# Four small PSUM drains of a decoder's cross attention move from VectorE to ScalarE, between two exponentials

## The chip, the core and the metric

The kernel runs on one core of one Trainium2 chip. The metric is the device time of one execution in microseconds (us).

## What is computed

One decoder layer on x (16 sequences of 256 rows of 128) with a context of 1601 rows of 64 for each sequence: a gated state-space block, then cross attention with 16 heads of 8, then eight experts of which each row takes one, with a layer norm behind each. The change lies in the cross attention:

```python
qh = (q @ Wq + bq).reshape(B, LQ, HEADS, D_K).transpose(0, 2, 1, 3)
kh = (k @ Wk + bk).reshape(B, LKV, HEADS, D_K).transpose(0, 2, 1, 3)
vh = (v @ Wv + bv).reshape(B, LKV, HEADS, D_K).transpose(0, 2, 1, 3)
scores = jnp.einsum('bhqd,bhkd->bhqk', qh, kh) * scale
attn = jax.nn.softmax(scores, axis=-1)
out = jnp.einsum('bhqk,bhkd->bhqd', attn, vh)
concat = out.transpose(0, 2, 1, 3).reshape(B, LQ, D_MODEL)
return concat @ Wo + bo
```

All is float32. Here B is 16, LQ 256, LKV 1601.

## The kernel before, in words

The kernel has three stages one after the other: the state-space stage (with the keys and values of the context), the attention stage (`attention_stage`, lines 1217 to 1849), and the experts. The attention stage loops over the 16 sequences (batches). One pass has 52 steps: 4 groups of 4 heads, and in each 13 tiles of 128 context rows (the last one of 65). Each engine has its own hand-written program, and they meet only at semaphores.

**TensorE** (lines 1598 to 1623) does in step s, in this order: the scores of the step in two halves (`ps_s`, L1609), one or more pairs of *units* (L1565), at some steps a *round*, and the product of the exponentials of step s-2 with the values (`attend`, L1577). In an even step there may be a second pair of units behind the product, and in an odd step the round comes last. A unit computes scores of a coming group once more, in the other layout, so that VectorE can find each row's maximum, which is put into the score product as one more row. The order of the units is worked out once by `units_at`, and runs 46 units ahead of the loop.

**Rounds** are the small products and transposes of the work around the attention. The table `ROUNDS` (lines 1134 to 1136) gives each its step: the last heads' normalisation at 3, the concatenation of the heads at 5, the output product at 7, the next batch's x turned at 8, maxima turned at 9, the q projection at 11, and so on, with the second turn of x at 33. Units and rounds share two PSUM banks (`ps_m`) in strict turns, the *ring*: TensorE may write a bank only when what stood in it two places earlier has been read. `emptied` (L1311) gives the semaphore for that: `reduced` for a unit pair and `bank_free` for a round. A round also waits for the round before it.

**VectorE** (lines 1830 to 1846) reads the ring in the same order: it reduces a unit pair to its maxima (`reduce`, L1719), and reads out a round (`drain`, L1725), which for four kinds is a plain copy or a copy with a bias: x (L1734), q (L1736), turn (L1738) and concat (L1740). Behind the pair of steps it does one small part of the layer norm (`end_batch`, L1770): part 4 gives the variance `a_ve` (L1791) at step 10, parts 5 and 6 are tiny products of 128x2 (L1796, L1798).

**ScalarE** (lines 1666 to 1680) does the two exponentials of each step (L1674), copies the heads' outputs (L1655), and behind step 11 takes the root of the variance (`root`, L1657), for which it waits for `a_ve`. The scores lie in three half-banks in turn, so that TensorE may write step s+1 once the first half of step s has been read.

**GpSimd** (L1472 on) waits in each batch for q (L1476: `bank_free` at the q round), then splits keys and q of the next batch into two parts with four instructions (`split`: L1443 twice, L1446 twice; the keys come first and third), all in SBUF. SyncE then copies the parts to `stack`.

These are the lines of the ring:

```python
if kt == 0:
    pe.wait_ge(S["row_in"], b * (ROW_IN * G4) + ROW_IN * (g + 1))
pe.wait_ge(S["exps"], released(b, HALVES, 2 * step + 1))
```

```python
pool.wait_ge(S["bank_free"], round_of(b, "q", 0))
split(b * 4 + 4)
```

Of the kernel before, what the change touches and what calls it, by code (L numbers as in the profile page):

```python
# [7 lines left out]
ALU = mybir.AluOpType  # L8
ACT = mybir.ActivationFunctionType
# [3 lines left out]
NB, L, D = 16, 256, 128  # L13
# [1092 lines left out]
def in_turn(eng, pairs, pair):  # L1106
# [5 lines left out]
    for j in range(pairs - 3, pairs):  # L1112
# [5 lines left out]
LK, DC = 1601, 64  # L1118
# [15 lines left out]
ROUNDS = {3: ("norm", 3), 5: ("concat", 0), 7: ("out", 0), 8: ("x", 0), 9: ("max", 1), 11: ("q", 0), 16: ("norm", 0),  # L1134
          22: ("max", 2), 29: ("norm", 1), 33: ("turn", 0), 35: ("max", 3), 38: ("logit", 0), 43: ("norm", 2), 45: ("rank", 0),
          48: ("max", 4)}
CHOOSE_AT, SLOT_AT = 38, 44
ORDER = [ROUNDS[s] for s in sorted(ROUNDS)]


def first_round(kind, n):

    return FIRST_ROUNDS.index((kind, n)) + 1


def round_of(b, kind, n):

    return b * len(ORDER) + len(FIRST_ROUNDS) + ORDER.index((kind, n)) + 1
# [12 lines left out]
def attended(s):  # L1161


    due = [s - 2]
    if due[0] % KT == 0:
        due = []
    elif due[0] % KT == 1:
        due = [due[0] - 1] + due
    return due
# [47 lines left out]
def attention_stage(nc, a, X, ident, pre):  # L1217
# [3 lines left out]
    with ExitStack() as ctx:  # L1221
        def sb(name, shape, dt=F32):
            return ctx.enter_context(nc.sbuf_tensor(name, shape, dt))
# [6 lines left out]
        bq = sb("bq", [P, 1])  # L1230
# [3 lines left out]
        xT = sb("xT", [P, L])  # L1234
        xf = sb("xf", [P, L])
        kq = sb("kq", [P, LK + L])
# [17 lines left out]
        ccT = sb("ccT", [P, L])  # L1254
# [17 lines left out]
        S = {n: ctx.enter_context(nc.semaphore("a_" + n)) for n in names}  # L1272
# [14 lines left out]
        def pv_done(b, s):  # L1287

            return b * STEPS + s + 1 + CREDIT + PAIRED
# [12 lines left out]
        def bank_of(kind, n, b):  # L1302


            if b is None and kind == "q":
                return ps_o[:, :, :].rearrange("p t l -> p (t l)")
            if b is None and kind == "x":
                return ps_m[:, 1, 0, :]
            return ps_m[:, place_of((kind, n), b), 0, :]
# [320 lines left out]
        @block.scalar  # L1630
        def _(act):
            act.preload_act_table_set("natural_log_exp_and_others")
            act.wait_ge(S["w_in"], 16 * N_W)
            act.sem_inc(S["exps"], CREDIT3)
            act.sem_inc(S["o_copied"], CREDIT)

            def drain(kind, n, rounds, b):

                act.wait_ge(S["bank_full"], rounds)
                bank = bank_of(kind, n, b)  # L1640
                if kind == "x":
                    last = act.activation(xT[:, :], bank[:, 0:L], ACT.Copy)
                elif kind == "q":
                    last = act.activation(kq[:, LK:], bank[:, 0:L], ACT.Identity, bias=bq[:, 0:1])
                last.then_inc(S["bank_free"], 1)

            def copy_o(b, g):

                if g < 0:
                    act.wait_ge(S["pv"], pv_done(b, -1))  # L1650
                    act.wait_ge(S["bank_full"], b * len(ORDER) + len(FIRST_ROUNDS) - 1)
                else:
                    act.wait_ge(S["pv"], pv_done(b, KT * g + KT - 1))
                    act.wait_ge(S["bank_full"], round_of(b, "out", 0) if g == 0 else round_of(b, "norm", g - 1))
                act.activation(oS[:, :], ps_o[:, g % 2, :], ACT.Copy).then_inc(S["o_copied"], 1)  # L1655

            def root(b):  # L1657

                act.wait_ge(S["ln_steps"], b * LN_STEPS + 5)
                act.activation(lnv[:, :], ve[:, :], ACT.Ln).then_inc(S["lnv_done"], 1)  # L1660
                act.wait_ge(S["lnv_done"], b + 1)
                act.activation(rr[:, 0, :], lnv[:, :], ACT.Exp, scale=-0.5).then_inc(S["r_ready"], 1)

            for kind, n in FIRST_ROUNDS[:-1]:
                drain(kind, n, first_round(kind, n), None)
            with nc.Fori(0, NB, engines=[mybir.EngineType.Activation], hint_back_edge=True) as b:
                for step in range(STEPS):
                    kt = step % KT
                    r = P if kt < KT - 1 else KR
                    act.wait_ge(S["pv"], pv_done(b, step - 2 * PAIRED))  # L1670
                    for half in (2 * step, 2 * step + 1):
                        i = half % 2
                        act.wait_ge(S["scores"], b * HALVES + half + 1)
                        act.activation(pT[0:r, step % (2 * PAIRED), 2 * i:2 * i + 2, :], ps_s[0:r, half % 3, :, :], ACT.Exp,  # L1674
                                       scale=DK ** -0.5).then_inc(S["exps"], 1)
                    for old in attended(step):
                        if old % KT == KT - 1:
                            copy_o(b, old // KT)
                    if step == END_AT + 5:
                        root(b)  # L1680
            copy_o(NB, -1)
            root(NB)

        @block.vector
        def _(dve):
            dve.memset(unit_col[:, :], 1.0).then_inc(S["small_done"], 1)
            for g in range(G4):
                last = dve.memset(stack[96:P, g, :].bitcast(F32), 1.0)
            last.then_inc(S["edge_done"], 1)
            dve.wait_ge(S["k_in"], 16)  # L1690
            for c, (k0, w) in enumerate(KCH):
                dve.tensor_copy(k_hi[:, k0:k0 + w], kq[:, k0:k0 + w]).then_inc(S["first_split"], 1)
                dve.wait_ge(S["first_split"], c + 1)
                last = dve.tensor_tensor(out=k_lo[:, k0:k0 + w], in0=kq[:, k0:k0 + w], in1=k_hi[:, k0:k0 + w].bitcast(F32), op=ALU.subtract)
# [29 lines left out]

            def drain(kind, n, rounds, b):  # L1725

                if kind == "max" and b is not None:
                    dve.wait_ge(S["row_in"], b * (ROW_IN * G4) + ROW_IN * n)
                dve.wait_ge(S["bank_full"], rounds)
                bank = bank_of(kind, n, b)  # L1730
                if kind == "max":
                    dve.tensor_copy(negT[:, :], bank[0:2 * HG, 0:P]).then_inc(S["bank_free"], 1)
                elif kind == "x":
                    dve.tensor_copy(xT[:, :], bank[:, 0:L]).then_inc(S["bank_free"], 1)  # L1734
                elif kind == "q":
                    dve.tensor_scalar(kq[:, LK:], bank[:, 0:L], bq[:, 0:1], None, ALU.add).then_inc(S["bank_free"], 1)  # L1736
                elif kind == "turn":
                    dve.tensor_copy(xf[:, :], bank[:, 0:L]).then_inc(S["bank_free"], 1)  # L1738
                elif kind == "concat":
                    dve.tensor_copy(ccT[:, :], bank[:, 0:L]).then_inc(S["bank_free"], 1)  # L1740
                elif kind == "logit":
                    dve.tensor_tensor(out=pre.lg[:, :, :], in0=bank[:, 0:2 * E].rearrange("p (t e) -> p t e", e=E),
                                      in1=pre.br[:, :].unsqueeze(1).to_broadcast([P, 2, E]), op=ALU.add).then_inc(S["bank_free"], 1)
                elif kind == "rank":
                    dve.wait_ge(pre.sems["sent"], b + 1)
                    place_first(dve, pre, bank).then_inc(pre.sems["routed"], 1)
                    dve.wait_ge(pre.sems["routed"], b * ROUTE + 6)
                    place_second(dve, pre, bank).then_inc(S["bank_free"], 1)
                elif kind == "norm":
                    v = bank[:, 0:L].rearrange("p (t h c) -> p t h c", t=2, h=HG)  # L1750
                    dve.reciprocal(rden[:, :, :], v[:, :, :, DK]).then_inc(S["o_rec"], 1)
                    dve.wait_ge(S["o_rec"], b * G4 + (1 if n == 3 else n + 2))
                    dve.tensor_tensor(out=cc[:, :, HG * n:HG * n + HG, :], in0=v[:, :, :, 0:DK],
                                      in1=rden[:, :, :].unsqueeze(3).to_broadcast([P, 2, HG, DK]), op=ALU.mult).then_inc(S["bank_free"], 1)
                elif kind == "out":
                    tiles = X[:, bass.ds(b * 2, 2), :] if not isinstance(b, int) else X[:, 2 * b:2 * b + 2, :]
                    dve.tensor_tensor(out=xa[:, :, :], in0=tiles, in1=bank[:, 0:L].rearrange("p (t d) -> p t d", t=2),
                                      op=ALU.add).then_inc(S["bank_free"], 1)
# [61 lines left out]
            for w in range(0, AHEAD, 2):  # L1820
                reduce(w, 0)
                if w == UNITS:
                    drain("max", 0, first_round("max", 0), None)
# [6 lines left out]
            with nc.Fori(0, NB, engines=[mybir.EngineType.DVE], hint_back_edge=True) as b:  # L1830
                for t in range(STEPS // 2):
# [7 lines left out]
                    for step in (2 * t, 2 * t + 1):  # L1839
                        n = step - END_AT if step < END_AT + 5 else step - END_AT - 2  # L1840
# [6 lines left out]
            for kind, n in ORDER[:3]:  # L1847
                drain(kind, n, round_of(NB, kind, n), NB)
# [387 lines left out]
```

## Time and profile before

| | |
|---|---|
| median of 3 runs | 2175.98 us (2175.08 to 2182.93) |
| the profiled execution | 2176.6 us |
| its span, first to last instruction | 2174.7 us |
| busy: TensorE, VectorE, ScalarE, GpSimd | 1845.8, 1792.1, 1341.3, 804.7 us |
| one batch, mid-loop (81 us of the span): the same four | 73.90, 72.01, 57.61, 29.55 us |
| mean granted clock of TensorE | 0.926 |

Busy times are read as shares of the span, and an engine's idle time in a row stands with the one that released it. The profiler's rows of single instructions, in order of time, show which of the waits ends last.

### The profile page before, as it was taken

How to read it: one execution, taken by the hardware profiler on the slowest of the kernel's cores; microseconds unless marked ns; L12 is line 12 of the kernel's file. 1: busy time of each engine (PE TensorE's matmuls, PEld its weight loads, DVE VectorE, ACT ScalarE, POOL GpSimd, SP SyncE). 2: the span in 40 equal slices, each digit the busy share in tenths (PEclk: the TensorE clock that was granted, in tenths of full speed). 3: DMA queues.
4: the chain of work that ended last, by engine and by line, in shares of the span. 5: the costliest groups of instructions: out<-in, count | busy, mean ns of one | idle time of the engine just before them, and what ended most of it. 6: DMA issues, size and time to landing. Idle time of an engine off the chain costs nothing. (4 is left out here: it accounts for less than half of the span.)

```text
span 2174.7 us, 47381 instructions
## 1 busy us (share of the span) xinstructions
PE 1845.8 (85%) x13740; PEld 951.4 (44%) x13741; DVE 1792.1 (82%) x2971; ACT 1341.3 (62%) x2574; POOL 804.7 (37%) x1257
## 2 busy tenths in 40 slices
PE   1788797988569899899899899899899899866997
PEld 1465575666323333333333333333333333334665
DVE  3988988889689889889889889889889889874554
ACT  1656555656317677677667767767767667753554
POOL 2444444446433433433433334334334334330222
PEclk9878978779759999999999999999999999986998
DMA  6711121111243333333333323323323323321100
GB/s 213 300 63 54 62 73 57 62 54 70 90 77 56 61 56 55 62 55 55 64 53 55 66 51 55 69 48 55 71 47 55 73 45 55 73 54 31 27 27 21
DMA packets 78624, 145.02 MB, mean 67 GB/s; under 512 B 43443, under 2 KB 56256, under 8 KB 78578
## 3 DMA queue, kind: packets, MB, share of 16 engines
q1 hardware_dynamic: 76242, 140.12, 28.8%
q0 software_dynamic: 2336, 4.35, 0.6%
q8 instruction: 21, 0.34, 0.1%
q14 instruction: 25, 0.20, 0.0%
HBM read 47.58 MB, written 48.46 MB: 44 GB/s over the span
## 5 line engine op out<-in xcount | busy, mean ns | idle before, releaser
L1674 ACT ACTIVATE pT<-ps_s 128x512 f32<-128x512 f32 (+1 forms) x1664 | 903.8, 596 | 403.9 <-PE ps_s L1609 380.2
L1719 DVE TENSOR_REDUCE mx<-ps_m 128x2 f32<-128x800 f32 (+1 forms) x1047 | 1005.0, 990 | 129.0 <-PE ps_m L1565 117.3
L1577 PE MATMUL ps_o<-pT,V 128*32 128x256 f32 (+1 forms) x6672 | 521.2, 391 | 0.0
L1565 PE MATMUL ps_m<-stack,qblk 64*128 64x400 f32 (+1 forms) x2094 | 415.1, 396 | 69.1 <-DVE mx L1719 47.3
L1609 PE MATMUL ps_s<-qblk,stack 64*128 64x512 f32 (+1 forms) x1664 | 395.8, 472 | 38.1 <-ACT pT L1674 34.0
L1450 POOL TENSOR_TENSOR qblk<-stack,own 128x1024 fp32r<-128x1024 f32 x68 | 128.9, 1896 | 594.4 <-DMA stack<-parts 507.3
L1565 PEld LDWEIGHTS ps_m<-stack,qblk 64*128 64x128 f32 x2094 | 199.2, 187 | 252.0 <-DVE mx L1719 165.3
L1609 PEld LDWEIGHTS ps_s<-qblk,stack 64*128 64x128 f32 (+1 forms) x1664 | 152.6, 180 | 266.7 <-ACT pT L1674 248.8
L1577 PEld LDWEIGHTS ps_o<-pT,V 128*32 128x32 f32 (+1 forms) x6672 | 138.3, 108 | 195.3 <-issue 123.3
L430 POOL TENSOR_TENSOR dB<-du,b_sb 128x1024 f32<-128x1024 f32 x56 | 163.1, 2913 | 156.4 <-ACT b_sb L664 154.2
L1460 POOL TENSOR_TENSOR V<-vn,bv 128x32 f32<-128x32 f32 (+1 forms) x884 | 187.8, 251 | 10.6 <-POOL qblk L1450 8.5
L980 DVE TENSOR_TENSOR_SCAN h<-dA,dB 128x1024 f32<-128x1024 f32 x64 | 176.9, 2765 | 2.9 <-ACT dA L671 2.2
L501 PE MATMUL ps_y<-hC,ident 128*128 128x256 f32 x512 | 145.8, 438 | 2.5 <-DVE y L902 2.5
L440 POOL TENSOR_TENSOR hC<-h,c_sb 128x1024 f32<-128x1024 f32 x32 | 81.6, 2550 | 141.5 <-DVE h L980 81.1
L501 PEld LDWEIGHTS ps_y<-hC,ident 128*128 128x128 f32 x512 | 108.5, 220 | 37.3 <-issue 13.9
L1443 POOL TENSOR_TENSOR parts<-kq,unit_col 128x1601 fp32r<-128x1601 f32 (+1 forms) x32 | 55.4, 1730 | 174.2 <-DVE kq L1736 172.9
L671 ACT ACTIVATE dA<-delta,a_neg 128x255 f32<-128x255 f32 x256 | 108.4, 500 | 6.7 <-DVE du L897 6.3
L1966 POOL DMA_INDIRECT out_dram<-out_rows,idt x39 | 38.3, 983 | 170.9 <-DVE out_rows L2183 163.0
L664 ACT ACTIVATE b_sb<-ps_b 128x1024 f32<-128x1024 f32 x64 | 65.2, 1019 | 38.7 <-PE ps_b L494 37.9
L529 PE MATMUL ps_kv<-ctxT,wk 64*128 64x512 f32 (+2 forms) x128 | 69.2, 625 | 22.6 <-ACT pick L701 22.0
L534 PE MATMUL ps_kv<-wv,ctxT 64*128 64x128 f32 x416 | 78.3, 335 | 3.0 <-ACT pick L705 1.4
L534 PEld LDWEIGHTS ps_kv<-wv,ctxT 64*128 64x128 f32 x416 | 64.5, 231 | 21.9 <-issue 12.2
(303 smaller groups left out, 2055.1 us busy)
## 6 DMA issues: line engine op xcount, KB each, us to landing
stack<-parts SPq DMA_DIRECT2D x272, 116.1 KB, 3.4
x_slots<-zero SPq DMA_DIRECT2D x32, 516.0 KB, 6.9
kq<-k_dram SPq DMA_DIRECT2D x18, 800.5 KB, 5.9
vn<-v_dram SPq DMA_DIRECT2D x17, 832.0 KB, 4.5
stack<-parts SPq DMA_DIRECT2D x136, 100.1 KB, 3.4
v_dram<-pick SPq DMA_DIRECT2D x16, 832.0 KB, 3.4
k_dram<-pick SPq DMA_DIRECT2D x16, 800.5 KB, 3.5
keys<-in_ctx_dram SPq DMA_DIRECT2D x16, 384.0 KB
```

The source lines that it names most:

```text
L430: pool.tensor_tensor(out=dB[:, c % 2, :, :], in0=du[:, :].unsqueeze(1).to_broadcast([P, CH, L]), in1=b_sb[:, c % 2, :, :], op=ALU.mult).th ...
L501: last = pe.matmul(ps_y[:, 0:L], ident[:, :], hC[:, hc_buf(c), n, :], start=(c == 0 and n == 0), stop=(c == NCH - 1 and n == CH - 1))
L534: last = pe.matmul(ps_kv[:, P * n:P * n + P], ctxT[rows, P * (t // 2):P * (t // 2) + P], wv2[rows, :], start=True, stop=True)
L671: last = act.activation(dA[:, c % 2, n, 1:], delta[:, 1:], ACT.Exp, scale=a_neg[:, k:k + 1])
L980: dve.tensor_tensor_scan(flat(h[:, c % 2, :, :]), flat(dA[:, c % 2, :, :]), flat(dB[:, c % 2, :, :]), 0.0, ALU.mult, ALU.add).then_inc(S[" ...
L1450: pool.tensor_tensor(out=qblk[:, g, :, :], in0=stack[:, g, LK:].bitcast(F32).unsqueeze(1).to_broadcast([P, HG, L]), in1=own[:, :, :].to_br ...
L1460: pool.tensor_tensor(out=V[0:p, t, heads, 0:DK], in0=vn[0:p, t, cols].rearrange("p (h d) -> p h d", d=DK), in1=b_v[0:p], op=ALU.add).then_ ...
L1565: pe.matmul(ps_m[:, place, strip, 0:cols], qblk[rows, g, head, P * tile:P * tile + P], stack[rows, g, k0:k0 + cols], start=True, stop=True ...
L1577: last = pe.matmul(ps_o[32 * h:32 * h + 32, g % 2, :], V[0:r, kt, HG * g + h, :], pT[0:r, s % (2 * PAIRED), h, :], start=(kt == 0), stop=( ...
L1609: pe.matmul(ps_s[0:r, (2 * step + strip) % 3, :, :], stack[rows, g, P * kt:P * kt + r], qblk[rows, g, 2 * strip:2 * strip + 2, :], start=T ...
L1674: act.activation(pT[0:r, step % (2 * PAIRED), 2 * i:2 * i + 2, :], ps_s[0:r, half % 3, :, :], ACT.Exp, scale=DK ** -0.5).then_inc(S["exps" ...
L1719: dve.tensor_reduce(out=mx[:, par, first:first + HG + 1:HG, quarter], in_=ps_m[:, place, :, 0:QUARTER[quarter][1]], op=ALU.max, axis=AX.X) ...
```

## The change

ScalarE reads out four kinds of round in the loop: concat, x, q and turn. VectorE passes over them. ScalarE has no place of its own for them: in an even step it reads out the rounds of that step and of the step before, between the two exponentials. So concat (round of step 5) is read in step 6, x in step 8, q (step 11) in step 12 and turn (step 33) in step 34. Concat of the last batch, behind the loop, goes to ScalarE too.

```diff
+ACT_KINDS = ("x", "q", "turn", "concat")
...
+                elif kind == "turn":
+                    last = act.activation(xf[:, :], bank[:, 0:L], ACT.Copy)
+                elif kind == "concat":
+                    last = act.activation(ccT[:, :], bank[:, 0:L], ACT.Copy)
                 last.then_inc(S["bank_free"], 1)
...
                     for half in (2 * step, 2 * step + 1):
                         i = half % 2
+                        for at in (step - 1, step) if i and step % 2 == 0 else ():
+                            if at in ROUNDS and ROUNDS[at][0] in ACT_KINDS:
+                                kind, n = ROUNDS[at]
+                                drain(kind, n, round_of(b, kind, n), b)
                         act.wait_ge(S["scores"], b * HALVES + half + 1)
...
             copy_o(NB, -1)
+            drain("concat", 0, round_of(NB, "concat", 0), NB)
             root(NB)
...
             def drain(kind, n, rounds, b):
 
+                if kind in ACT_KINDS:
+                    return
...
-                elif kind == "x":
-                    dve.tensor_copy(xT[:, :], bank[:, 0:L]).then_inc(S["bank_free"], 1)
-                elif kind == "q":
-                    dve.tensor_scalar(kq[:, LK:], bank[:, 0:L], bq[:, 0:1], None, ALU.add).then_inc(S["bank_free"], 1)
-                elif kind == "turn":
-                    dve.tensor_copy(xf[:, :], bank[:, 0:L]).then_inc(S["bank_free"], 1)
-                elif kind == "concat":
-                    dve.tensor_copy(ccT[:, :], bank[:, 0:L]).then_inc(S["bank_free"], 1)
```

ScalarE around steps 11 and 12, before. `a_lnv` and `a_rr` are the root behind step 11, the rows with 65 partitions the exponentials of step 12:

```order
L1659 ISA
L1660 ACTIVATE a_lnv<-a_ve 128x2
L1661 REGISTER_ALU
L1662 ACTIVATE a_rr<-a_lnv 128x2
L1670 REGISTER_ALU
L1673 REGISTER_ALU
L1674 ACTIVATE pT<-ps_s 65x512
L1673 REGISTER_ALU
L1674 ACTIVATE pT<-ps_s 65x512
```

The same place now:

```order
L1664 ISA
L1665 ACTIVATE a_lnv<-a_ve 128x2
L1666 REGISTER_ALU
L1667 ACTIVATE a_rr<-a_lnv 128x2
L1675 REGISTER_ALU
L1682 REGISTER_ALU
L1683 ACTIVATE pT<-ps_s 65x512
L1640 REGISTER_ALU
L1645 ACTIVATE kq<-ps_m,bq 128x256
L1682 REGISTER_ALU
L1683 ACTIVATE pT<-ps_s 65x512
```

The read of q now stands behind the root and the first exponential of step 12.

VectorE at the end of steps 10 and 11, before:

```order
L1719 TENSOR_REDUCE mx<-ps_m 128x2
L1729 REGISTER_ALU
L1736 TENSOR_SCALAR kq<-ps_m,bq 128x256
L1775 REGISTER_ALU
L1791 SCALAR_TENSOR_TENSOR a_ve<-a_mom 128x2
```

and now:

```order
L1728 REGISTER_ALU
L1729 TENSOR_REDUCE mx<-ps_m 128x2
L1728 REGISTER_ALU
L1729 TENSOR_REDUCE mx<-ps_m 128x2
L1779 REGISTER_ALU
L1795 SCALAR_TENSOR_TENSOR a_ve<-a_mom 128x2
```

The variance follows the reduction at once. TensorE's order is what it was.

## Rows read from the trace of the kernel before

**Rows 1.** The page's costliest groups (line, engine, op, count; busy, mean ns; idle, releaser).

```profile
L1674 ACT ACTIVATE pT<-ps_s 128x512 f32<-128x512 f32 (+1 forms) x1664 | 903.8, 596 | 403.9 <-PE ps_s L1609 380.2
L1719 DVE TENSOR_REDUCE mx<-ps_m 128x2 f32<-128x800 f32 (+1 forms) x1047 | 1005.0, 990 | 129.0 <-PE ps_m L1565 117.3
```

**Rows 2.** Groups by line, shapes apart: copies of 256 columns on ScalarE.

```profile
L1655 ACT ACTIVATE oS<-ps_o 128x256 f32<-128x256 f32 x65 | 25.4, 390 | 1.6 <-PE ps_o L1577 0.9
...
L1644 ACT ACTIVATE kq<-ps_o,bq 128x256 f32<-128x256 f32 x1 | 0.5, 475 | 1.3 <-PE ps_o L1536 1.3
```

**Rows 3.** Source line 1734 (count, ns min/median/max, first and last start in us).

```profile
L1734 DVE COPY xT<-ps_m x16: 411/415/417, 652.2 to 1869.2; 128x256 f32<-128x256 f32 x16
```

**Rows 4.** Timeline at concat, step 6 (start us, duration us, engine; in brackets idle, releaser).

```profile
809.31 1.09 ACT L1674 ACTIVATE pT<-ps_s 128x512 f32<-128x512 f32 x2 [0.47 <-PE ps_s L1609]
...
809.67 2.85 DVE L1719 TENSOR_REDUCE mx<-ps_m 128x2 f32<-128x800 f32 x3 [0.31 <-PE ps_m L1565]
...
810.03 0.45 PE L1565 MATMUL ps_m<-stack,qblk 64*128 64x400 f32 x2
```

**Rows 5.** Timeline at turn, step 34.

```profile
853.12 0.44 PE L1565 MATMUL ps_m<-stack,qblk 64*128 64x400 f32 x2
853.19 0.42 DVE L1738 COPY xf<-ps_m 128x256 f32<-128x256 f32 x1
853.32 1.08 ACT L1674 ACTIVATE pT<-ps_s 128x512 f32<-128x512 f32 x2 [0.45 <-PE ps_s L1609]
...
853.69 2.84 DVE L1719 TENSOR_REDUCE mx<-ps_m 128x2 f32<-128x800 f32 x3
...
854.06 0.45 PE L1565 MATMUL ps_m<-stack,qblk 64*128 64x400 f32 x2
```

**Rows 6.** Timeline at x, steps 8 and 9.

```profile
812.85 1.08 ACT L1674 ACTIVATE pT<-ps_s 128x512 f32<-128x512 f32 x2 [1.01 <-PE ps_s L1609]
...
813.43 0.43 PE L1520 MATMUL ps_m<-ident,xs 128*128 128x128 f32 x2 [0.42 <-DVE xa L1757]
...
814.98 0.41 DVE L1734 COPY xT<-ps_m 128x256 f32<-128x256 f32 x1
...
815.12 0.45 PE L1565 MATMUL ps_m<-stack,qblk 64*128 64x400 f32 x2 [0.68 <-DVE mx L1719]
...
815.70 1.89 DVE L1719 TENSOR_REDUCE mx<-ps_m 128x2 f32<-128x800 f32 x2 [0.31 <-PE ps_m L1565]
815.84 1.08 ACT L1674 ACTIVATE pT<-ps_s 128x512 f32<-128x512 f32 x2 [1.91 <-PE ps_s L1609]
```

**Rows 7.** Timeline at q, steps 11 and 12.

```profile
820.41 0.44 PE L1609 MATMUL ps_s<-qblk,stack 64*65 64x512 f32 x2
...
820.52 0.48 DVE L1736 TENSOR_SCALAR kq<-ps_m,bq 128x256 f32<-128x256 f32 x1
...
821.10 0.20 ACT L1660 ACTIVATE a_lnv<-a_ve 128x2 f32<-128x2 f32 x1 [0.89 <-DVE a_ve L1791]
```

**Rows 8.** Timeline behind q: GpSimd's key splits, VectorE's tiny product, what follows.

```profile
821.08 2.85 POOL L1443 TENSOR_TENSOR parts<-kq,unit_col 128x1601 fp32r<-128x1601 f32 x1 [9.38 <-DVE kq L1736]
...
824.70 3.03 POOL L1446 TENSOR_TENSOR parts<-kq,parts 128x1601 fp32r<-128x1601 f32 x1
...
826.23 1.51 DVE L1798 TENSOR_TENSOR a_rr<-a_rr,a_ve 128x2 f32<-128x2 f32 x1
...
827.94 0.99 DVE L1719 TENSOR_REDUCE mx<-ps_m 128x2 f32<-128x800 f32 x1
...
828.99 0.45 PE L1565 MATMUL ps_m<-stack,qblk 64*128 64x402 f32 x2 [1.11 <-DVE mx L1719]
```

**Rows 9.** The tiny products elsewhere: line 1798 in all batches, and the stage's last moments.

```profile
L1798 DVE TENSOR_TENSOR a_rr<-a_rr,a_ve x17: 163/1505/1518, 663.5 to 1942.3; 128x2 f32<-128x2 f32 x17
...
1942.63 1.89 POOL L1450 TENSOR_TENSOR qblk<-stack,own 128x1024 fp32r<-128x1024 f32 x1 [9.03 <-DMA stack<-parts]
1942.66 1.88 DVE L1802 TENSOR_TENSOR a_rstd<-a_rr 128x2 f32<-128x2 f32 x1
```

## The prediction

> **What bounds the kernel now.** I read three views: the page for the size of the stage, the groups by line for durations, and the rows of single instructions for the waits. The page has VectorE's unit reductions as the costliest group of the kernel, 1005.0 us, with 129.0 us of idle time ahead of them, nearly all of it for TensorE; ScalarE's exponentials are busy for 903.8 us and idle for 403.9 us [rows 1]. So it looks as if VectorE is the fuller one, and work should go from it to ScalarE. The average does not tell what an edit is worth, though. The loop is one ring: VectorE waits for a unit, TensorE for a free bank or an exponential, ScalarE for scores. What each copy costs has to be read at its own place.
>
> There are 16 passes: the copy of x starts from 652.2 to 1869.2 us in 16 batches, which is 1217.0/15 = 81.13 us a batch [rows 3]. All batches repeat one pattern, so I work out one of them (from 806 us on) and multiply by 16. A change of 0.5% (10.9 us, 0.68 us a batch) is about what a measurement of this kernel can tell from none.
>
> **What is removed.** VectorE loses four instructions a batch: concat (0.42 us as turn, its like), x 0.41, turn 0.42 and q 0.48 [rows 5 to 7], 1.73 us a batch or 27.7 us in all. That is the most the change could give, if VectorE never waited. At each place I ask when the next reduction could have started without the copy:
>
> - concat: the next reduction starts at 809.67 after 0.31 us of idle time, for its unit [rows 4]. It would start at 809.67 without the copy too. Gain 0.
> - x: the next reduction starts at 815.70 after 0.31 us of idle time, for a unit that started at 815.12 and ended at 815.57 (0.13 us is the hand-over from unit to reduction) [rows 6]. Gain 0.
> - turn: the next reduction starts at 853.69, right behind the copy. But its unit ran from 853.12 to 853.56, and with the 0.13 us of hand-over it could not start before 853.69 [rows 5]. Gain 0.
> - q: the unit that follows stands behind scores that end at 820.85 on TensorE [rows 7], so the gain is below 0.1 us. I take 0. The variance `a_ve` comes some 0.5 us sooner, and ScalarE's root, which idles 0.89 us for it [rows 7], with it. That pays for the copy of q on ScalarE (0.475 us), so the second exponential of step 12 ends where it did.
>
> All four copies stood in gaps of VectorE.
>
> **What is added, and where it is late.** ScalarE copies 256 columns from PSUM in 0.390 us, with a bias in 0.475 us [rows 2]. Two exponentials take 1.09 us where one takes 0.596 us, so the second starts 0.49 us behind the first [rows 1, 4]; the copy now takes that place. It is the freeing of the bank that matters, as the unit pair two places on waits for it.
>
> - concat: 809.31 + 0.49 + 0.39 = 810.19. With 0.06 us to TensorE (a reduction that ends at 828.93 lets the unit at 828.99 go [rows 8]) the unit pair that started at 810.03 [rows 4] starts at 810.25. Its maxima can be taken from 810.25 + 0.45 + 0.13 = 810.83. Back-to-back reductions follow each other in (2.85 - 0.99)/2 = 0.93 us, so this one started at 810.60. VectorE is **0.23 us** late, TensorE and the scores behind the unit 0.22. As all three engines of the ring are late by as much, nothing downstream gives it back.
> - turn: 853.32 + 0.49 + 0.39 + 0.06 = 854.26 in place of 854.06; maxima from 854.84 in place of 853.69 + 0.93 = 854.62 [rows 5]. **0.22 us**.
> - x: the transposes end at 813.86, so ScalarE's copy ends near 814.3, before VectorE's (815.39). The second exponential of step 8 ends near 814.9 in place of 813.93, but ScalarE has nothing to do until 815.84 [rows 6]. **0**.
> - q: the first exponential of step 12 can start at about 820.95, behind scores that end at 820.85. The copy of q ends at 820.95 + 0.49 + 0.48 = 821.92, where VectorE's ended at 821.00 [rows 7]: 0.92 us later.
>
> What waits for q is GpSimd: its first split starts at 821.08, 0.08 us behind the copy of q [rows 7, 8]. GpSimd is idle for over half of a batch, so I would call that free if it were not for one row. The product of 128x2 on L1798 takes 1.51 us. It starts at 826.23 and ends at 827.74; the third split, the second over the keys, runs from 824.70 to 827.73 [rows 8]. This is no accident: L1798 takes 1.505 us in the median of 17, but 0.163 us in the last, behind the loop, where no split runs. And the last `a_rstd`, as small, takes 1.88 us, from 1942.66 to 1944.54, while a GpSimd instruction holds from 1942.63 to 1944.52 [rows 9]. A VectorE product of two SBUF tensors ends when GpSimd's does. The Trainium skill, SBUF — State Buffer, section "SBUF: two separate sides", has this as a rule: VectorE and GpSimd share one port pair, which one of them holds for a whole instruction while the other is blocked. By that rule too the move of q costs, and the trace agrees, in the 1.35 us by which L1798 is too long.
>
> VectorE is what TensorE waits for right behind it: the next reduction starts at 827.94, and the unit at 828.99 has waited 1.11 us for its end [rows 8]. So in each batch a chain runs from the copy of q over GpSimd's splits to L1798 and into the ring. A q that is 0.92 us later makes the end of L1798 0.92 us later. The delay of the unit behind q (0.45 to 0.6 us on VectorE, by the sum used at concat) runs beside this, and is covered by it. **0.92 us**. If L1798 were long for another reason, only those 0.5 us would be left, 1.0 us a batch and 2192 in all.
>
> **The sum.** 0.23 + 0.22 + 0 + 0.92 = 1.37 us a batch, 21.9 us in 16. The concat behind the loop costs the same on either engine within 0.03 us. The profiled execution took 2176.6 us (0.6 above the median of the runs shown): 2176.6 + 21.9 = **2198.5 us**, 1.0% slower.
>
> **Bounds.** Concat and turn: 0 each if a gap further on takes them in, 0.4 each if ScalarE's copy waits for its own semaphore work between exponentials. q: at least 0.5, the delay of the next reduction without any lock; at most 1.3, the copy (0.48), the full first exponential (0.60) and some 0.2 of waiting. Together 0.5 to 2.1 us a batch, 8 to 34 us.
>
> **Rivals.**
> 1. *VectorE is the bound, and gets its time back.* For it: 1005.0 us of reductions with 129.0 us of idle time [rows 1]. Against it: all four copies stand in gaps. It decides if reductions further on start earlier than their units now allow, that is if the brackets in rows 4 and 6 do not name the true wait. The full price is -27.7 us, 2149; with half of it 2163. The Trainium skill, Perfetto Trace Analysis, "Optimizing Scalar/DVE Operations", advises to move work to ScalarE where VectorE is saturated; by this rule the change would be a gain. Chance 0.08.
> 2. *The small delays are given back.* The ring has places where ScalarE idles 1.91 us (step 9) [rows 6]. If a chain outside it (a DMA, the maxima's row) sets the pace in part of a batch, concat and turn cost nothing and q only part: at most 0.68 us a batch, 2177 to 2187. Against it: the transfers of a batch start from the scores of the same batch and so move with the ring. Chance 0.11.
> 3. *ScalarE becomes a bound as well.* Behind q it runs without a gap for some steps; if the root does not come earlier, its copies there add to the ring ahead of L1798, and the copies' full 1.65 us come on top of q's 0.92: 2.57 us a batch, 2218. Against: ScalarE idles at all four places, 0.47, 1.01, 0.89 and 0.45 us [rows 4 to 7]. Chance 0.10.
>
> **The numbers.** My case has 0.71, from 2187 to 2212. The range takes it in with the nearer edge of the second rival: 2186 to 2212. Faster by over 0.5%: 0.08, the first rival. Within 0.5%: 0.11. Slower: 0.81.
>
> **What would show it.** In the new profile of a batch: VectorE has the idle time where the copies were, not an earlier reduction; the unit behind concat and turn waits for ScalarE's copy, some 0.2 us; the first key split starts near 0.9 us later behind the q product; L1798 is longer than 1.51 us or starts later, and still ends with the third split; the batch takes 82.5 us in place of 81.13. I am wrong if L1798 ends before the split does, if batches are shorter, or if ScalarE has no idle time left at steps 8 and 12.

## The result, and the profile after

The changed kernel took 2201.63 us in the median of 4 runs (2196.41 to 2202.49), the kernel before 2177.8 us in 4 (2175.08 to 2182.93). The ratio is 1.0107 with a 95% interval of 1.0087 to 1.0127: slower by 1.1%. The profiled execution took 2201.09 us, with a span of 2198.8 us.

The page after has what the change set out to do, and a longer span beside it.

```profile
PE 1849.3 (84%) x13740; PEld 951.3 (43%) x13741; DVE 1778.1 (81%) x2906; ACT 1362.6 (62%) x2639; POOL 802.3 (36%) x1257
```

VectorE has 65 instructions fewer and ScalarE 65 more. VectorE is busy for 14.0 us less (1792.1 before), not for the 27.7 us of the copies. The groups by line say where the rest is, and what became of the idle time (copies on ScalarE; the reductions and the tiny product on VectorE).

```profile
L1645 ACT ACTIVATE kq<-ps_m,bq 128x256 f32<-128x256 f32 x16 | 7.4, 463 | 0.0
L1643 ACT ACTIVATE xT<-ps_m 128x256 f32<-128x256 f32 x17 | 6.5, 384 | 13.9 <-PE ps_m L1521 13.9
L1649 ACT ACTIVATE ccT<-ps_m 128x256 f32<-128x256 f32 x17 | 6.4, 378 | 1.6 <-PE ps_m L1548 1.6
L1647 ACT ACTIVATE xf<-ps_m 128x256 f32<-128x256 f32 x16 | 6.0, 378 | 0.0
```

```profile
L1729 DVE TENSOR_REDUCE mx<-ps_m 128x2 f32<-128x800 f32 x786 | 758.5, 988 | 112.4 <-PE ps_m L1566 104.1
L1729 DVE TENSOR_REDUCE mx<-ps_m 128x2 f32<-128x804 f32 x261 | 259.3, 994 | 60.1 <-PE ps_m L1566 60.1
...
L1802 DVE TENSOR_TENSOR a_rr<-a_rr,a_ve 128x2 f32<-128x2 f32 x17 | 33.2, 1954 | 0.0
```

The reductions' idle time went from 129.0 us [rows 1] to 112.4 + 60.1 = 172.5 us: VectorE waits where it copied. The product of 128x2 (L1798 before, L1802 now) has 33.2 us in place of 24.3, and the product ahead of it (L1796 before, L1800 now) 477 ns on the mean in place of 152, 5.5 us more in all.

The source lines of the q copy, of the tiny product and of the exponentials give the length of a batch (count, ns min/median/max, first and last start).

```profile
L1645 ACT ACTIVATE kq<-ps_m,bq x16: 462/463/463, 654.3 to 1900.1; 128x256 f32<-128x256 f32 x16
...
L1802 DVE TENSOR_TENSOR a_rr<-a_rr,a_ve x17: 160/2067/2069, 659.4 to 1968.6; 128x2 f32<-128x2 f32 x17
...
L1683 ACT ACTIVATE pT<-ps_s x1664: 582/597/630, 628.0 to 1960.9; 128x512 f32<-128x512 f32 x171, 65x512 f32<-65x512 f32 x14
```

A batch takes 1245.8/15 = 83.05 us in place of 81.13 [rows 3], 1.92 us more. I compared the start of each step's first exponential, counted from that of its batch's step 0, in the median over 14 batches (the first and the last left out). In the profiled execution the change is late by:

| step | 6 | 7 to 11 | 12 | 13 to 16 | 17 | 20 | 22 to 34 | 35 to 45 | 50 |
|---|---|---|---|---|---|---|---|---|---|
| us | 0 | 0.20 | -0.39 | 0.16 | 1.06 | 2.47 | 2.18 | 2.38 | 2.27 |

The steps up are at concat (0.20), behind q (0.90 at step 17), once more in steps 19 and 20, and at turn (0.19). The batches are of two kinds: five of the 14 take 82.2 us and nine take 83.3 to 83.5. They part in steps 18 to 20. Up to there all of them are alike. Behind step 18 the medians of the table are those of the longer kind, so they stand above the 1.92 us of the mean.

**Concat and turn.** The timeline of one batch at concat (start us, duration us, engine; in brackets idle time and releaser):

```profile
808.99 0.60 ACT L1683 ACTIVATE pT<-ps_s 128x512 f32<-128x512 f32 x1 [0.47 <-PE ps_s L1610]
809.35 0.99 DVE L1729 TENSOR_REDUCE mx<-ps_m 128x2 f32<-128x800 f32 x1 [0.63 <-PE ps_m L1566]
809.48 0.38 ACT L1649 ACTIVATE ccT<-ps_m 128x256 f32<-128x256 f32 x1
809.75 0.60 ACT L1683 ACTIVATE pT<-ps_s 128x512 f32<-128x512 f32 x1
809.91 0.19 PEld L1566 LDWEIGHTS ps_m<-stack,qblk 64*128 64x128 f32 x2 [0.61 <-ACT ccT L1649]
...
810.50 1.89 DVE L1729 TENSOR_REDUCE mx<-ps_m 128x2 f32<-128x800 f32 x2 [0.16 <-PE ps_m L1566]
```

The copy starts 0.49 us behind the first exponential. The unit pair waits for it (`ACT ccT`), and VectorE idles 0.63 us ahead of one reduction, where before it copied and idled 0.31, and 0.16 ahead of the next, which followed without a gap in [rows 4].

**q.** The same batch behind the q product:

```profile
821.28 0.46 ACT L1645 ACTIVATE kq<-ps_m,bq 128x256 f32<-128x256 f32 x1
...
821.82 2.85 POOL L1444 TENSOR_TENSOR parts<-kq,unit_col 128x1601 fp32r<-128x1601 f32 x1 [10.52 <-ACT kq L1645]
...
824.19 0.50 DVE L1800 TENSOR_TENSOR a_rr<-a_rr 128x2 f32<-128x2 f32 x1
...
825.44 3.02 POOL L1447 TENSOR_TENSOR parts<-kq,parts 128x1601 fp32r<-128x1601 f32 x1
...
826.41 2.07 DVE L1802 TENSOR_TENSOR a_rr<-a_rr,a_ve 128x2 f32<-128x2 f32 x1
...
829.73 0.45 PE L1566 MATMUL ps_m<-stack,qblk 64*128 64x402 f32 x2 [1.67 <-DVE mx L1729]
```

This batch's step 0 is at 799.82, that of [rows 8] at 800.14. Taken from there, GpSimd's first split starts at 22.00 us in place of 20.94, late by 1.06, of which 0.20 come from concat and 0.86 from q. The third split ends at 828.46 and the tiny product at 828.48, again as one. The other product, L1800, is held too now: it ends at 824.69, and the first split at 824.67. TensorE's wait for the reduction behind them grew from 1.11 to 1.67 us.

**The half-speed stretch.** Windows of 5 us from step 17 on, the first of a batch of 82.2 us, the second of one of 83.4 (columns: busy us and count of PE, PEld, DVE, ACT, POOL; granted clock; DMA share, GB/s):

```profile
core 0: us, PE busy (x) PEld busy (x) DVE busy (x) ACT busy (x) POOL busy (x), PEclk, DMA share, GB/s
...
913.90:918.90 5.00, 5.00 (x50) 1.97 (x48) 4.96 (x8) 4.34 (x8) 0.00 (x0) 1.00 0.86 119
...
1078.30:1083.30 5.00, 5.00 (x38) 1.83 (x36) 4.31 (x7) 3.24 (x6) 0.00 (x0) 0.66 0.85 117
```

The granted clock is 0.66 on the mean of the second: some 3 us at 1.2 GHz in place of 2.4. Its products with the values show it, eight of them in each row (the second row is at half speed):

```profile
1078.36 0.64 PE L1578 MATMUL ps_o<-pT,V 128*32 128x256 f32 x8
...
1079.84 1.08 PE L1578 MATMUL ps_o<-pT,V 128*32 128x256 f32 x8
```

That is the second step up in the table, 1.2 us in nine of 14 batches. In the profile before, the granted clock is 1.00 in the whole loop but for its first 10 us.

### The profile page after: what moved, and what is told of

Same layout as the page of the kernel before. It is cut to its first block and busy times, and to the rows that moved or that the text cites. A ratio compares the mean times of both kernels' runs of the same rounds, so it can differ in the third digit from the quotient of the medians.

```text
span 2198.8 us, 47381 instructions
## 1 busy us (share of the span) xinstructions
PE 1849.3 (84%) x13740; PEld 951.3 (43%) x13741; DVE 1778.1 (81%) x2906; ACT 1362.6 (62%) x2639; POOL 802.3 (36%) x1257
## 5 line engine op out<-in xcount | busy, mean ns | idle before, releaser
L1729 DVE TENSOR_REDUCE mx<-ps_m 128x2 f32<-128x800 f32 (+1 forms) x1047 | 1007.2, 990 | 172.5 <-PE ps_m L1566 164.2
L1578 PE MATMUL ps_o<-pT,V 128*32 128x256 f32 (+1 forms) x6672 | 529.3, 397 | 0.0
L1451 POOL TENSOR_TENSOR qblk<-stack,own 128x1024 fp32r<-128x1024 f32 x68 | 129.0, 1897 | 609.2 <-DMA stack<-parts 545.3
L430 POOL TENSOR_TENSOR dB<-du,b_sb 128x1024 f32<-128x1024 f32 x56 | 158.1, 2823 | 158.0 <-ACT b_sb L664 153.4
L440 POOL TENSOR_TENSOR hC<-h,c_sb 128x1024 f32<-128x1024 f32 x32 | 83.4, 2606 | 136.9 <-DVE h L980 71.6
L705 ACT ACTIVATE pick<-ps_kv 128x512 f32<-128x512 f32 (+1 forms) x64 | 32.9, 514 | 66.0 <-PE ps_kv L534 66.0
```

The lines of the kernel that those rows point to most:

```text
L430: pool.tensor_tensor(out=dB[:, c % 2, :, :], in0=du[:, :].unsqueeze(1).to_broadcast([P, CH, L]), in1=b_sb[:, c % 2, :, :], op=ALU.mult).th ...
L440: pool.tensor_tensor(out=hC[:, hc_buf(c), :, :], in0=h[:, 1, :, :], in1=c_sb[:, :, :], op=ALU.mult).then_inc(S["hc_odd"], 1)
L1451: pool.tensor_tensor(out=qblk[:, g, :, :], in0=stack[:, g, LK:].bitcast(F32).unsqueeze(1).to_broadcast([P, HG, L]), in1=own[:, :, :].to_br ...
L1578: last = pe.matmul(ps_o[32 * h:32 * h + 32, g % 2, :], V[0:r, kt, HG * g + h, :], pT[0:r, s % (2 * PAIRED), h, :], start=(kt == 0), stop=( ...
L1729: dve.tensor_reduce(out=mx[:, par, first:first + HG + 1:HG, quarter], in_=ps_m[:, place, :, 0:QUARTER[quarter][1]], op=ALU.max, axis=AX.X) ...
```

## The experiments

The stages that no edit touches take longer in one run than in another: the loop's first exponential starts between 628.0 and 641.6 us over the profiles of all these kernels (634.2 before, 628.0 after). The loop's first batch does the same, from 80.5 to 88.4 us. So I give the ratio of the whole times for each run, and the length of a batch from the starts of the q copy, which holds next to nothing of either. "Late" and "sooner" at a step are against the kernel before, in the median over 14 batches as in the table.

**q back on VectorE** (concat, x and turn stay on ScalarE):

```diff
-ACT_KINDS = ("x", "q", "turn", "concat")
+ACT_KINDS = ("x", "turn", "concat")
...
+                elif kind == "q":
+                    dve.tensor_scalar(kq[:, LK:], bank[:, 0:L], bq[:, 0:1], None, ALU.add).then_inc(S["bank_free"], 1)
```

> ScalarE reads out x, turn and concat; q is back on VectorE. My theory (the delay of q is what counts, over GpSimd's splits and the blocked product of 128x2): only concat 0.20 and turn 0.19 us a batch are left, 0.4 us in 16 batches = 6 us over the kernel before, 2182 to 2184; batches of 81.5 us; no stretch of lower granted clock in mid-loop behind step 17; the product of 128x2 at 1.5 us as before. Rival (all four reads on ScalarE cost alike, as they stretch its chain): three quarters of the 24 us, 2194.

2182.03 us, ratio 1.0028 (1.0013 to 1.0043), 81.57 us a batch. Late by 0.20 from step 7, 0.30 from step 17, 0.49 from step 35, 0.46 at the end. All clocks stayed full in mid-loop. That is the 0.4 us that I expected, and not the rival's. The extra 0.1 at step 17 was not expected and is not explained.

**q alone on ScalarE:**

```diff
-ACT_KINDS = ("x", "q", "turn", "concat")
+ACT_KINDS = ("q",)
```

VectorE has its branches for concat, x and turn back, and the concat behind the loop.

> ScalarE reads out q alone. My theory: 1.5 us a batch of the 1.9 measured (0.9 for the later end of GpSimd's key split, and in most batches some 1.2 more, where TensorE's matmuls run at half speed for about 3 us behind its longer wait), 2176 + 20 = 2194 to 2200; the product of 128x2 near 2.07 us. Rival (reads cost alike): 6 us, 2182.

2189.06 us, ratio 1.0066 (1.0041 to 1.0090), 81.89 us a batch. Late by 0.85 at step 17 and by no more behind it. The product of 128x2 took 1954 ns on the mean, as with the change. Alone, q costs 0.76 us a batch, and the other three cost 0.44. But the half-speed stretch did not come in any batch, though TensorE's gap was 1.67 us here too, as in the change:

```profile
832.04 0.45 PE L1566 MATMUL ps_m<-stack,qblk 64*128 64x402 f32 x2 [1.67 <-DVE mx L1730]
```

On this point the expectation was wrong.

**Parts 5 to 9 of the layer norm four steps later, on the kernel before:**

```diff
-                        n = step - END_AT if step < END_AT + 5 else step - END_AT - 2
-                        if END_AT <= step < END_AT + 5 or END_AT + 7 <= step < END_AT + LN_STEPS + 2:
+                        n = step - END_AT if step < END_AT + 5 else step - END_AT - 6
+                        if END_AT <= step < END_AT + 5 or END_AT + 11 <= step < END_AT + LN_STEPS + 6:
```

> The kernel before, with parts 5 to 9 of the layer norm four steps later, behind GpSimd's splits. My theory (the product of 128x2 waits for the key split to end): it takes 0.16 us as in the last one of the stage, VectorE is there 1.35 us sooner, and the batch gets 1.0 to 1.35 us shorter: 16 to 21 us faster than before, 2155 to 2160. Rival (this product is long for its own sake, or because of what stands ahead of it): it stays at 1.5 us and the time at 2176.

2165.21 us, ratio 0.9948 (0.9930 to 0.9965), 80.37 us a batch. The product:

```profile
L1798 DVE TENSOR_TENSOR a_rr<-a_rr,a_ve x17: 149/151/160, 665.4 to 1925.9; 128x2 f32<-128x2 f32 x17
```

0.151 us in place of 1.505: it is not long for its own sake. Step 17 is 1.18 us sooner than before. At step 24 only 0.81 us are left; my reading, which no run isolates, is that the moved parts now stand among reductions that follow without a gap. From step 26 on it is 0.68, and there TensorE waits 0.1 us for something else, the row of maxima of the next four heads. The gain in time was smaller than I expected (2165.21 us and not 2155 to 2160).

**The same on the changed kernel:**

> The changed kernel with the same parts four steps later. My theory: q's later copy then costs only the wait of the unit two places on, so that 0.4 to 0.7 us a batch are left over the run with late parts and VectorE's copies: 2162 to 2170, faster than before and than the change; no longer wait of TensorE in step 16, and no stretch of half speed behind it. Rival (q on ScalarE costs its 0.9 us on any path): 1.9 us a batch over that run, 2186 to 2190.

2184.71 us, ratio 1.0038 (1.0024 to 1.0052), 81.63 us a batch: 1.26 us over the run before it. Neither number of mine was met. Up to step 25 it did what my theory says: 1.00 us sooner than the kernel before at step 17, where the run with VectorE's copies was 1.18, and the 0.18 between them are concat's. At step 26 it lost 1.0 us at once:

```profile
923.60 0.50 PE L1610 MATMUL ps_s<-qblk,stack 64*128 64x512 f32 x2 [1.20 <-DMA qblk<-negT]
```

TensorE waits for the row of maxima. On SyncE's queue that row stands behind the copies to `stack` and the load of the next keys, and these wait for all four splits, so for q:

```profile
916.93 0.38 SPq L1335 DMA_DIRECT2D kq<-k_dram  x1
...
919.24 1.31 SPq L1366 DMA_DIRECT2D qblk<-negT  x2
```

That is a second chain that hangs on q. Counted from step 0, the load of the keys is issued at 35.14 us in place of 34.08 in the run before it and lands at 41.10 in place of 40.05; the row was issued only 0.18 us later, but lands at 41.42 in place of 40.37, and step 26 follows 0.65 us behind it in both (medians over 14 batches). In the change itself it does not show, as the ring is late there by as much: its load lands at 41.11, and step 26 is at 43.87.

**Parts 6 to 9 two steps later, on the kernel before:**

```diff
-                        n = step - END_AT if step < END_AT + 5 else step - END_AT - 2
-                        if END_AT <= step < END_AT + 5 or END_AT + 7 <= step < END_AT + LN_STEPS + 2:
+                        n = step - END_AT if step < END_AT + 5 else 5 if step == END_AT + 7 else step - END_AT - 4
+                        if END_AT <= step < END_AT + 5 or step == END_AT + 7 or END_AT + 10 <= step < END_AT + LN_STEPS + 4:
```

> The kernel before, with parts 6 to 9 of the layer norm two steps later (part 5 stays), so that the product of 128x2 comes just behind the key split, and the last parts one pair of steps later. My theory: it takes 0.16 us and the ring is 1.2 us sooner at step 17; of this some 0.4 us come back where the moved parts now stand, 80.3 us a batch, 2160 to 2165. Rival (what counts is when the parts stand, not the split): no gain, 2176.

2170.66 us, ratio 0.9956 (0.9937 to 0.9975), 80.42 us a batch. The product takes 0.15 us, step 17 is 1.18 us sooner, and 0.7 are left from step 26 on: the same as with four steps. The batch is as expected (80.3), the whole time is longer than the 2160 to 2165 that I gave.

**Keys split first, on the kernel before.** GpSimd no longer waits for q ahead of the keys:

```diff
-                    (k_hi, kq[:, 0:LK], None), (q_hi, kq[:, LK:], None),
-                    (k_lo, kq[:, 0:LK], k_hi), (q_lo, kq[:, LK:], q_hi),
+                    (k_hi, kq[:, 0:LK], None), (k_lo, kq[:, 0:LK], k_hi),
+                    (q_hi, kq[:, LK:], None), (q_lo, kq[:, LK:], q_hi),
...
+                    if n == 2:
+                        pool.wait_ge(S["bank_free"], q_round)
...
-                pool.wait_ge(S["bank_free"], round_of(b, "q", 0))
-                split(b * 4 + 4)
+                pool.wait_ge(S["ln_steps"], b * LN_STEPS + 4)
+                split(b * 4 + 4, round_of(b, "q", 0))
```

> The kernel before, where GpSimd splits the keys first (both parts, from part 4 of the layer norm on) and waits for q only ahead of q's own two splits. My theory (a chain from q over the key split to the product of 128x2): the product takes 0.16 us, the ring is 1.2 us sooner at step 17, the transfers to stack and the row of maxima behind them come over 2 us sooner, so nothing gives the gain back: 79.8 to 80.2 us a batch, 15 to 21 us faster, 2155 to 2161. Rival (the step behind is bound by something else, as in the run with late parts, which had 0.6 us given back from step 17 to 24): 80.4 us a batch, 2165.

2162.92 us, ratio 0.9924 (0.9908 to 0.9941), 80.07 us a batch. The product stands where it stood, and only the splits beside it are gone:

```profile
L1800 DVE TENSOR_TENSOR a_rr<-a_rr,a_ve 128x2 f32<-128x2 f32 x17 | 2.6, 151 | 0.0
```

So it was GpSimd's split that held it. Nothing of the gain is given back. It is 0.96 us at step 17 and not 1.2, as step 12 is 0.21 us late: the first split now holds the variance, 357 ns on the mean in place of 152.

**The same on the changed kernel:**

> The changed kernel (ScalarE reads out x, q, turn, concat) with the same order of GpSimd's splits. My theory: q's later copy is harmless once no key split waits for it; 0.20 for concat, 0.19 for turn and at most 0.2 for q are left over the run with keys first and VectorE's copies: 6 to 10 us over it, 2162 to 2169, and 30 us faster than the change. No stretch of half speed. Rival (the copy of q costs 0.8 us on any path): 19 us over that run, 2178.

2174.90 us, ratio 0.9986 (0.9973 to 0.9999), 81.01 us a batch, 0.94 us over the run before it. That is the rival's size, and more than the 6 to 10 us that I expected. The rows show that it is not the copy's own time:

```profile
903.31 0.95 DVE L1797 SCALAR_TENSOR_TENSOR a_ve<-a_mom 128x2 f32<-128x2 f32 x1
```

```profile
901.39 2.85 POOL L1446 TENSOR_TENSOR parts<-kq,unit_col 128x1601 fp32r<-128x1601 f32 x1 [6.83 <-DVE a_mom L1795]
```

The variance ends at 904.26 with the split (904.24). ScalarE's root waits for it, and the first exponential of step 12 and the copy of q stand behind the root. I had moved the split in front of another small product.

**A filler on TensorE, in the changed kernel:** six products of 64 columns in step 16, into columns that nobody reads, ahead of the unit with the long wait.

```diff
+                        if step == 16:
+                            for _ in range(6):
+                                pe.matmul(ps_m[:, 0, 1, 448:512], ident[:, :], ident[:, 0:64], start=True, stop=True)
```

> The changed kernel with six small products on TensorE in step 16, into 64 columns that nobody reads, in its longest idle gap of a batch. Nothing else is changed. My theory (the stretch at half speed behind step 17 comes from the longer idle gap): no matmul at half speed in mid-loop, all batches take 82.2 us as the five that had none: 11 us faster than the change, 2188 to 2192. Rival (the lower clock comes with the time or the load, whatever TensorE did just before): 9 or so of 15 batches still take 83.4 us, 2201.

2194.60 us, ratio 1.0080 (1.0062 to 1.0098), 82.25 us a batch. TensorE's gap ahead of the unit is gone (the first row counts two for each of the six products):

```profile
831.53 1.55 PE L1623 MATMUL ps_m<-ident 128*128 128x64 f32 x12
833.27 0.45 PE L1566 MATMUL ps_m<-stack,qblk 64*128 64x402 f32 x2 [0.19 <-DVE mx L1732]
```

All windows from step 17 on have a clock of 1.00, and all batches behind the first take 82.17 to 82.35 us. Late by 0.20 from step 7, 1.05 from step 17, 1.23 from step 35, 1.11 at the end. That is the change without its half-speed stretches. The batch is as I expected, the whole time 2.6 us above the range that I gave.

**The variance sooner** (part 4 with part 3, and the key split waits for it), with VectorE's copies and with ScalarE's. The edit against the run with keys first:

```diff
-                pool.wait_ge(S["ln_steps"], b * LN_STEPS + 4)
+                pool.wait_ge(S["ln_steps"], b * LN_STEPS + 5)
...
-                        if END_AT <= step < END_AT + 5 or END_AT + 7 <= step < END_AT + LN_STEPS + 2:
+                        if END_AT <= step < END_AT + 4 or END_AT + 7 <= step < END_AT + LN_STEPS + 2:
                             end_batch(b, n)
+                        if step == END_AT + 3:
+                            end_batch(b, 4)
```

> The kernel before with keys split first, and the variance (part 4) one pair of steps sooner, with the key split waiting for it. My theory (in the run with keys first the first key split blocked the variance, 0.37 us in place of 0.15, and with it ScalarE's root and step 12): the variance takes 0.16 us, step 12 comes 0.4 us sooner than in the kernel before and not 0.2 later, and the batch is 0.2 to 0.5 us shorter than with keys first (80.06): 79.5 to 79.9, 2153 to 2160. Rival (step 12 does not matter, as VectorE sets the pace behind it): 80.06, 2163.

2165.29 us, ratio 0.9941 (0.9919 to 0.9963), 79.95 us a batch. Step 12 is 0.61 us sooner than in the kernel before, but 0.15 from step 14 on and 1.12 from step 17 on: only 0.16 us of it reach step 17. The variance is free (0.161 us). The batch lies between what I expected (79.5 to 79.9) and the rival's 80.06, and the whole time is no better than with keys first, within the intervals.

> The same on the changed kernel, where the variance was blocked for 0.95 us and the copy of q stood behind the late root. My theory: concat 0.20, turn 0.19 and 0.3 to 0.5 for q are left over the run with the variance sooner and VectorE's copies, 0.7 to 0.9 us a batch, 11 to 15 us: moving the four reads is a loss even with the chain over GpSimd gone. Rival (the whole of q's cost was the blocked variance): 0.4 us a batch, 6 us.

2162.87 us, ratio 0.9941 (0.9921 to 0.9961), 80.29 us a batch, 0.34 over the run before it: 0.19 for concat, 0.19 for turn, nothing for q. The rival was right. With GpSimd off its path, the copy of q on ScalarE costs nothing in the loop. The whole times of the two runs can't be told apart (2165.29 and 2162.87); the difference stands in the batches alone.

**The copies ahead of both exponentials**, in the gap in which ScalarE waits for scores, and only x between them. First on the change, then on the last run:

```diff
-                        for at in (step - 1, step) if i and step % 2 == 0 else ():
+                        for at in ((step - 1, step)[i],) if step % 2 == 0 else ():
```

> The changed kernel, where ScalarE reads out concat, q and turn ahead of both exponentials of the even step, in the gap in which it waits for the scores, and only x between them. My theory (not the engine but the moment of the read costs): concat and turn then cost 0, and q ends behind the root at about 0.4 us later than VectorE's copy (0.9 in the change): 0.3 to 0.5 us a batch over the kernel before, 81.4 to 81.6, 2181 to 2185, no stretch at half speed. Rival (a read on ScalarE costs its own time, wherever it stands): 82.2 to 83 us a batch, 2195 to 2200.

2188.51 us, ratio 1.0052 (1.0032 to 1.0072), 81.97 us a batch. No delay at concat, 0.37 at step 17, none at turn. Eight of 14 batches take 81.3 to 81.5 us, as expected; six take 82.4 to 82.7, as they have a half-speed stretch in steps 18 to 20. I had expected none, and 2181 to 2185 us. TensorE's gap is 1.64 us. The 0.37 us fit the chain over GpSimd: its first split starts 0.37 us later than in the kernel before. With q alone both numbers were 0.85, in the change both were 1.06.

> The same placement on the run with the variance sooner and ScalarE's copies (80.29 us a batch). My theory: concat and turn give back their 0.19 us each, q stays free: 79.8 to 80.0 us a batch, as with VectorE's copies (79.95) or a little below, 2155 to 2162. Rival: 80.3, no change, since the copies still take their time on ScalarE.

2157.65 us, ratio 0.9899 (0.9879 to 0.9920), 79.94 us a batch, as with VectorE's copies (79.95). It is the fastest run of the study, and its loop says that the four copies are not what made it so.

## Why the prediction held, and where it did not

- *All four copies stood in gaps of VectorE, gain 0*: right. The reductions' idle time rose by 43.5 us, and no step came sooner than before but step 12, where the root ran ahead.
- *Concat 0.23 and turn 0.22*: measured 0.20 and 0.19. *x: 0*: 0.
- *q's copy 0.92 us later, the split and the blocked product as much, and the ring with them*: 0.86 at the split, 0.85 at step 17 in the run with q alone. That the block was GpSimd's is shown by the runs in which the product took 0.15 us once no key split ran beside it, above all the one with keys first, where the product stayed at its place.
- *The delay of the unit behind q, 0.45 to 0.6 us, beside this chain and as its lower bound*: this term was too large. With q alone VectorE is 0.38 us late at the product ahead of the blocked one, but steps 13 to 16 are 0.05 us sooner than before, and in the pair of runs with later parts nothing of it reaches step 17: they are 0.18 us apart there, which is concat's.
- *The sum of 1.37 us a batch*: in the run with the filler it is 82.25 - 81.13 = 1.12 us (0.12 of the 1.23 us at step 35 comes back in steps 46 to 51, which I had excluded by "nothing downstream gives it back"). In the change it is 1.92. **The term that was missing** is what TensorE's longer wait sets off: the clock, 1.2 us in nine of 14 batches, 0.8 us a batch. I had the 1.11 us of waiting in the rows, and put no price on its growing.
- *2198.5 us*: the profiled execution took 2201.09. The agreement is in part luck. The loop is longer by 33.0 us (1332.9 us from first to last exponential against 1299.9) where I had 21.9 (its first batch alone by 3.5); 6.2 us came back as the stages before the loop, which the change does not touch, were shorter, and 2.7 behind it.
- *Rivals*: VectorE did not get its time back. Little was given back downstream. ScalarE did not become a bound. But a second chain from q (splits, `stack`, key load, row of maxima) lay just behind the first, and it showed when the first was taken away.

What stays open: why one gap of 1.67 us was followed by half speed in nine of 14 batches of the change and in none of the run with q alone, and one of 1.64 us in six of 14. The filler shows that with the gap filled it does not come in the change; that the gap alone brings it is not shown. The gap is equally long to 0.02 us in all 16 batches of the change, so its length alone does not decide. What else differs is when it comes: the batches of the run with q alone are all within 0.2 us of each other behind the first, those of the change are not. Whether that matters, no run tests.

## What to carry to other kernels

Before work is moved off a busy engine, look at the row behind each instruction: if the next one still waits for something else, the move gains nothing, and what counts is when the result is ready for those who wait for it. A tiny instruction that takes ten times its usual time can mark a resource held elsewhere; find whose end it shares, and follow that engine back to what started it. Here moving the start of GpSimd's key split gave 0.8%, while the four copies gave nothing on either engine once they were well placed.

## What the runs showed of the hardware that I had not expected

A wait of TensorE of 1.67 us in mid-loop, between stretches in which it was busy, can be followed by about 3 us at 1.2 GHz, at a price of 1.2 us; the gaps of 1.11 us (before) and 1.20 us (q back) were not, in any batch. And the wait for GpSimd does not stand as idle time of VectorE in the rows, but in the duration of the instruction that is held: 0.50, 0.95, 1.5 and 2.07 us for operations on 128x2 that take 0.15 elsewhere.
